# Folding latents into queries with a contraction over 128 rows instead of 64

## The chip, the core and the metric

The kernel runs on one core of a Trainium2 chip, as one program. Its engines are TensorE (PE; PEld is its weight load), VectorE (DVE), ScalarE (ACT), GpSimd (POOL) and SyncE (SP), which issues the transfers. They run side by side and wait for one another through semaphores. The metric is the time of one execution in microseconds (us) as the device measures it; the profile is of one more execution of the same program.

## The reference

A decoder of two layers over 2048 tokens of width 256: an attention, a mixture of eight experts, a second attention and a gated feed-forward part, each behind a layer norm and added to its input. The change lies in the second attention. It has 16 heads and works through latents of 64 numbers per token, one for queries and one for keys and values:

```python
kv_c = _linear(x, d_kv_w, d_kv_b)            # 64 per token
k_c  = _linear(kv_c, u_k_w, u_k_b)           # 16 heads x 128
k_r  = rope(_linear(kv_c, qr_w, qr_b))       # 16 heads x 64
v    = _linear(kv_c, u_v_w, u_v_b)
q_c_lat = _linear(x, d_q_w, d_q_b)           # 64 per token
q_c  = _linear(q_c_lat, u_q_w, u_q_b)
q_r  = rope(_linear(q_c_lat, qr_w, qr_b))
scores = concat(q_c, q_r) . concat(k_c, k_r) / sqrt(192)
probs  = softmax(scores)                     # no mask
out    = _linear(probs . v, out_w, out_b)
```

Because k_c is a product with the latent kv_c, a head's query can be folded: q_c . k_c = (q_lat · uq^T · uk) · kv_lat up to biases. The kernel scores a folded query of 64 numbers against the latent and a rotated part of 64 against the rotated key, 128 rows in all.

## The kernel before, in words

**Latents.** `lat_hi` and `lat_lo` hold the latents of all tokens, 128 rows by 2048 columns: rows 0 to 63 (`rotary`) the query latents, rows 64 to 127 (`latent`) the key and value latents. Nearly every matrix in this part is kept as a rounded part (`_hi`) and its rest (`_lo`), and a product is made of three: rest by high, high by rest, high by high.

**Preparation (`prepare`, up to 786 us).** TensorE forms the 16 fold matrices uq^T·uk of 64 by 64. ScalarE writes them to `fold_hi` (L1268) and VectorE their rests to `fold_lo` (L1172). Both tiles have 17 slots of 64 columns; slot 0 is zero (L1158), slot 1 + h is head h. GpSimd clears parts of `kv16` and `kvs` (L1287 to L1290), then waits for the latents and copies their lower half into the key tiles (L1300), and places the first head's weights (`place_weights`, L1054). A barrier of all engines ends the preparation.

**Pieces (`project`).** Queries and keys of the next head are made in twelve pieces while the present head runs, one behind the scores of each of its first twelve tiles. Pieces go in threes, one three for each 512 tokens. The first two (kind 0 and 1, "rotary pieces") use `wr_hi` and `wr_lo`, weights of 128 rows, and give the two halves of the rotation for queries and keys at once. The third (kind 2, "fold piece") multiplies slots h and h + 1 of the fold tiles with the query latents alone, 64 rows. The slot below lands in rows 0 to 63 of the bank, which nobody reads; head h's folded query lands in rows 64 to 127. All pieces of the loop write the same bank, psPb. VectorE takes the rotary pieces (`rotate`, L1630), ScalarE the fold piece (`fold`, L1811). GpSimd adds the two halves up to `whole` and `whole_k` (`add_up`, L1944), in the tile of the fold piece, as soon as the first subtraction of that tile is done, and takes rests of queries and keys in the two tiles after (L1953, L1960).

**The loop over 256 tiles.** A tile is one head by 128 queries; its 2048 keys are done in two halves g. The order on each engine is written out by hand:

- TensorE: scores of tile n + 1, both halves (twelve products, L1500 to L1502), the piece if there is one, the context of tile n - 2 (32 products, L1517 and L1518), and, if tile n - 9 is in an odd head, its output product (five, L1553).
- VectorE: the minimum of each half (L1645), the shift (L1653), a rotation, the reciprocal for tile n - 2 (L1671), and the two subtractions prob - high of 128 by 1024 (`low`, L1661). Of these, the minimum of half 0 of the next tile stands ahead of the first subtraction, and the reciprocal ahead of the second. The reciprocal waits for the output product too, where there is one.
- ScalarE: the exponential (L1840) and the cast to the high part (L1850) of each half, the scaling of the context (L1859), the output's copy (L1874), the fold piece and the roundings.
- GpSimd: besides the pieces, splits the context (`split`, L1974 to L1978) and adds outputs (L1989). Most of it waits for the end of a subtraction on VectorE.
- SyncE issues a DMA transpose of each half's two parts, as soon as its subtraction is done, for TensorE's context.

The functions that the change touches follow, with what calls them.

Of the kernel before, what the change touches and what calls it, by code (L numbers as in the profile page):

```python
# [6 lines left out]
F32 = mybir.dt.float32  # L7
BF16 = mybir.dt.bfloat16
F16 = mybir.dt.float16
F32R = mybir.dt.float32r  # L10
ACT = mybir.ActivationFunctionType
ALU = mybir.AluOpType
AX_X = mybir.AxisListType.X

P = 128
# [29 lines left out]
def decoder_two_layers(nc, x_in, wq0, bq0, wk0, bk0, wv, bv, wout, bout, rwT, ewT, eb3, c_pick,  # L45
# [5 lines left out]
    NH, HD = 16, 16  # L51
    E, O = 8, D
    EO = E * O
    C, DH = 64, 128
# [3 lines left out]
    pe, dve, act, pool, sp = nc.tensor, nc.vector, nc.scalar, nc.gpsimd, nc.sync  # L58
    top = ExitStack()

    def sb(ctx, name, shape, dt=F32, side=None):
        return ctx.enter_context(nc.sbuf_tensor(name, shape, dt, side=side))
# [951 lines left out]
    def second_attention():  # L1014
# [10 lines left out]
        for b in range(2):  # L1025
            k_hi.append(sb(L, f"k_hi{b}", [P, T], F32R))
            k_lo.append(sb(L, f"k_lo{b}", [P, T], F32R))
        fold_hi = sb(L, "fold_hi", [C, 1 + NH, C], F32R)
        fold_lo = sb(L, "fold_lo", [C, 1 + NH, C], F32R)
        KW, ONE, REST = 2 * C + 2, C, C + 2  # L1030
        kv16 = sb(L, "kv16", [P, NT, KW], F16)
        BT_all = sb(L, "BT", [P, 3, NH // 2, D], BF16)
# [25 lines left out]
        def prepare():  # L1058
# [84 lines left out]
            def vector():  # L1143
# [11 lines left out]
                for w in (*wr_hi, *wr_lo):  # L1155
                    dve.tensor_scalar(w[:, :], ident[:, :], 0.0, None, ALU.mult)
                for w in (fold_hi, fold_lo):
                    ins = dve.tensor_scalar(w[:, 0, :], ident[0:C, 0:C], 0.0, None, ALU.mult)  # L1158
                ins.then_inc(filled, 1)
                dve.wait_ge(root_ready, 1)  # L1160
                dve.reciprocal(rstd[:, :], rstd[:, :]).then_inc(dve_step.sem, 1)
# [7 lines left out]
                def fold_rest(g):  # L1169
                    heads = slice(1 + 8 * g, 9 + 8 * g)  # L1170
                    dve.wait_ge(fold_high, g + 1)
                    dve.scalar_tensor_tensor(out=fold_lo[:, heads, :], in0=six[4 + g][0:C, :].rearrange("p (h c) -> p h c", c=C),  # L1172
                                             scalar=-SCALE, in1=fold_hi[:, heads, :].bitcast(F32), op0=ALU.mult,
                                             op1=ALU.subtract).then_inc(fold_low, 1)

                def take_turned(j):
# [59 lines left out]
            def scalar():  # L1236
                act.wait_ge(scale_ready, 1)
                act.activation(top_kv[latent, NB:NB + 1], scale_col[latent, 0:1], ACT.Sqrt)
                act.wait_ge(second_loaded, SECOND_LOADS)
                for r in range(2):  # L1240
                    act.activation(qr_hi[r][:, :, :], qr_s[r][:, :, :], ACT.Copy, scale=scale_col[:, 0:1]).then_inc(qr_high, 1)
                for g in range(8):
                    m, odd = divmod(g, 2)
                    act.wait_ge(bt_ready, g + 1)
                    act.copy(BTf[odd * C:(odd + 1) * C, 2 * m:2 * m + 2, :],
                             six[g % 4][0:C, :].rearrange("p (s n) -> p s n", n=D)).then_inc(bt_taken, 1)
                    if g == 5:
                        act.wait_ge(var_ready, 1)
                        act.activation(rstd[:, :], rstd[:, :], ACT.Sqrt).then_inc(root_ready, 1)
                act.wait_ge(mean_ready, 1)  # L1250
                for t in range(1, NT, 2):
                    act.activation(hC[:, t, :], x2[:, t, :], ACT.Identity, bias=minus_mean[:, t:t + 1],
                                   scale=rstd[:, t:t + 1]).then_inc(rows_a, 1)

                def take_turned(j):
                    act.wait_ge(turned, 2 * j + 2)
                    act.copy(hCT[:, 1, j * BANK:(j + 1) * BANK], six[2 * (j % 2) + 1]).then_inc(turned_a, 1)

                def latent_high(j):
                    cols = slice(j * BANK, (j + 1) * BANK)  # L1260
                    act.wait_ge(lat_ready, j + 1)
                    act.activation(lat_hi[:, cols], six[4 + j % 2], ACT.Identity, bias=blat_s[:, 0:1]).then_inc(lat_high, 1)
                    act.activation(kvs[latent, cols], six[4 + j % 2][latent, :], ACT.Identity,
                                   bias=blat_s[latent, 0:1]).then_inc(lat_kv, 1)

                for g in range(2):
                    act.wait_ge(fold_ready, g + 1)
                    act.activation(fold_hi[:, 1 + 8 * g:9 + 8 * g, :], six[4 + g][0:C, :].rearrange("p (h c) -> p h c", c=C),  # L1268
                                   ACT.Copy, scale=-SCALE).then_inc(fold_high, 1)
                take_turned(0)  # L1270
                for j in range(NB):
                    if j + 1 < NB:
                        take_turned(j + 1)
                    if j == 0:
                        act.wait_ge(bt_taken, 8)
                        act.copy(BT[0], BTf).then_inc(bt_high, 1)
                    latent_high(j)
                    if j == 2:
                        act.wait_ge(bt_rest, 1)
                        act.copy(BT[1], BTr).then_inc(bt_mid, 1)  # L1280
                for g in range(NB):
                    act.wait_ge(kv_ready, g + 1)
                    act.copy(kv16[:, PER * g:PER * (g + 1), 0:C],
                             six[g].rearrange("p (m c) -> p m c", c=P)[:, :, C:2 * C]).then_inc(kv_high, 1)

            def gpsimd():
                pool.memset(kv16[:, :, ONE:ONE + 1], 1.0)  # L1287
                pool.memset(kv16[:, :, ONE + 1:REST], 0.0).then_inc(pool_step.sem, 1)
                pool.wait_ge(pool_step.sem, pool_step.next())
                pool.memset(kvs[rotary, :], 0.0).then_inc(cleared, 1)  # L1290
                pool.wait_ge(cleared, 1)
                for j in range(NB):
                    cols = slice(j * BANK, (j + 1) * BANK)
                    pool.wait_ge(lat_high, j + 1)
                    pool.wait_ge(lat_low, j + 1)
                    for b in range(2):
                        for dst, src in ((k_hi[b], lat_hi), (k_lo[b], lat_lo)):
                            if pool_step.n:
                                pool.wait_ge(pool_step.sem, pool_step.n)
                            pool.tensor_copy(dst[latent, cols], src[latent, cols].bitcast(F32)).then_inc(pool_step.sem, 1)  # L1300
                            pool_step.next()
                pool.wait_ge(pool_step.sem, pool_step.n)
                pool.wait_ge(filled, 1)
                pool.wait_ge(qr_low, 2)
                place_weights(0)
# [147 lines left out]
        def tensor():  # L1453
            def project(head, piece):
# [15 lines left out]
                    pe.matmul(bank, wr_hi[kind][:, :], lat_hi[:, cols], start=False, stop=True).then_inc(piece_ready, 1)  # L1470
                else:
                    fl2, fh2 = (w[:, head:head + 2, :].rearrange("p a n -> p (a n)") for w in (fold_lo, fold_hi))
                    pe.matmul(bank, fl2, lat_hi[0:C, cols], start=True, stop=False)  # L1473
                    pe.matmul(bank, fh2, lat_lo[0:C, cols], start=False, stop=False)
                    pe.matmul(bank, fh2, lat_hi[0:C, cols], start=False, stop=True).then_inc(piece_ready, 1)

            def scores(n, g):
                if n >= TILES:
# [700 lines left out]
```

## Time and profile before

| | |
|---|---|
| three timed executions, us | 2445.79, 2440.64, 2439.83; median 2440.64 |
| the profiled execution, us | 2438.56, its span 2437.2 |
| mean granted TensorE clock | 0.978 of full speed |
| busy share of the span | PE 90%, PEld 65%, DVE 86%, ACT 75%, POOL 45% |

Busy shares are means over four parts of the program with different limits. TensorE's products are pipelined and their ends are modelled, so how fast TensorE goes is read from the distance between starts, not from a product's length. A row of the order of time has the start, the length, the engine, the line, the operation, the tile written and the tiles read, the shape, and in brackets the idle time ahead of it and what ended that. "64*128" is the part of the TensorE array used, rows contracted by columns written. Waits name the engine that came last; idle time of an engine that is not on the chain costs nothing.

### The profile page before, as it was taken

Reading aid. Unit: us, or ns where it says so; the run is one execution under the profiler, and the core shown is the slowest. Engines: PE = TensorE matmul, PEld = TensorE weight load, DVE = VectorE, ACT = ScalarE, POOL = GpSimd, SP = SyncE. Lnnn points to the kernel's source line nnn. Section 1 sums busy time; section 2 is a strip of 40 time slices with the busy share of each in tenths; the row PEclk is TensorE's granted clock in tenths of the full one; section 3 lists DMA queues with packets and bytes.
Section 4 is the critical chain, followed back from the end, with each engine's and each line's share of the span. In section 5 each row is a group of like instructions: output and inputs, shape, how many; then the busy total and the mean of one; then the engine's idle time right before and its main releaser. Section 6 shows DMA issues by size and latency. Waiting matters only on the chain.

```text
span 2437.2 us, 50592 instructions
## 1 busy us (share of the span) xinstructions
PE 2195.6 (90%) x18456; PEld 1584.9 (65%) x18544; DVE 2099.6 (86%) x3122; ACT 1821.8 (75%) x2608; POOL 1100.1 (45%) x1464
## 2 busy tenths in 40 slices
PE   4888888869998899999999999999999999988899
PEld 2444444446665567777777777777777777766687
DVE  6888888869996999999999999999999999987421
ACT  4877777735555789889888888888888888877311
POOL 3312111102224577657667667657666666622200
PEclk9999999979998899999999999999999999999899
DMA  3000000040000699999999999999999999999000
GB/s 130 1 2 2 2 1 2 2 109 10 1 1 1 115 189 199 197 194 196 193 195 196 192 197 196 195 196 196 196 198 197 191 200 198 200 193 196 22 18 18
DMA packets 1119318, 300.69 MB, mean 123 GB/s; under 512 B 1107232, under 2 KB 1116416, under 8 KB 1118208
## 3 DMA queue, kind: packets, MB, share of 16 engines
q1 hardware_dynamic: 1116224, 295.21, 70.0%
q8 instruction: 150, 2.46, 0.4%
q10 hardware_dynamic: 2848, 2.23, 0.3%
q14 instruction: 96, 0.79, 0.1%
HBM read 18.45 MB, written 2.10 MB: 8 GB/s over the span
## 4 chain that ended last, share of the span: by engine, by line
PE 28%; DVE 22%; issue 6%; DMA 6%; ACT 5%; POOL 1%; SPq 0%; DVEq 0%; ACTq 0%; POOLq 0%
DVE lows L1645 10%; DVE parts L1661 9%; DMA partsT<-parts 6%; PE psOb L1517 4%; PE psS L1500 4%; PE psS L1597 4%; PE psS L1502 3%; PE psS L1501 3%; ACT prob L1840 2%; PE psOb L1518 2%; PE psOb L1553 2%; ACT parts L1850 2%; PE psOb L1617 1%; PE psPb L1617 1%; PE psPb L1473 1%
## 5 line engine op out<-in xcount | busy, mean ns | idle before, releaser
L1661 DVE TENSOR_TENSOR parts<-prob,parts 128x1024 f16<-128x1024 f32 x512 | 672.0, 1312 | 24.1 <-ACT parts L1850 22.7
L1840 ACT ACTIVATE prob<-psS,shift 128x1024 f32<-128x1024 f32 x512 | 574.5, 1122 | 136.4 <-DVE shift L1653 132.9
L1645 DVE TENSOR_REDUCE lows<-psS 128x1 f32<-128x1024 f32 x512 | 622.1, 1215 | 5.8 <-PE psS L1502 5.1
L1850 ACT CAST parts<-prob 128x1024 f16<-128x1024 f32 x512 | 537.4, 1050 | 32.5 <-DMA partsT<-parts 28.9
L1500 PE MATMUL psS<-k_hi,q_lo 128*128 128x512 f32 x1024 | 446.3, 436 | 78.3 <-ACT prob L1840 71.1
L1517 PEld LDWEIGHTS psOb<-kv,partsT 128*128 128x128 f16 x4096 | 356.2, 97 | 98.9 <-issue 74.8
L1517 PE MATMUL psOb<-kv,partsT 128*128 128x130 f16 x4096 | 397.1, 221 | 19.7 <-DMA partsT<-parts 19.3
L1502 PE MATMUL psS<-k_hi,q_hi 128*128 128x512 f32 x1024 | 407.5, 398 | 0.0
L1501 PE MATMUL psS<-k_lo,q_hi 128*128 128x512 f32 x1024 | 405.3, 396 | 0.0
L1518 PE MATMUL psOb<-kv,partsT 128*128 128x66 f16 x4096 | 386.9, 192 | 0.0
L1518 PEld LDWEIGHTS psOb<-kv,partsT 128*128 128x128 f16 x4096 | 360.0, 98 | 1.0 <-issue 1.0
L599 ACT ACTIVATE PT<-psS 128x1024 bf16<-128x1024 f32 (+1 forms) x320 | 277.8, 899 | 61.3 <-PE psS L400 37.6
L1500 PEld LDWEIGHTS psS<-k_hi,q_lo 128*128 128x128 f32 x1024 | 193.9, 189 | 184.6 <-ACT prob L1840 149.7
L1974 POOL TENSOR_TENSOR both_sums<-both_sums 128x64 f32<-128x64 f32 x256 | 180.3, 704 | 166.8 <-DVE parts L1661 138.3
L1502 PEld LDWEIGHTS psS<-k_hi,q_hi 128*128 128x128 f32 x1024 | 193.6, 189 | 46.1
L1501 PEld LDWEIGHTS psS<-k_lo,q_hi 128*128 128x128 f32 x1024 | 195.1, 191 | 25.7
L656 POOL TENSOR_TENSOR qB<-nmT,blocks 32x512 bf16<-32x512 bf16 x64 | 73.4, 1147 | 300.5 <-DVE qB L507 297.9
L491 DVE TENSOR_REDUCE pm<-psT 128x1 f32<-128x512 f32 (+3 forms) x256 | 156.4, 611 | 35.5 <-PE psT L374 23.4
L400 PE MATMUL psS<-qB,kT 128*128 128x512 bf16 (+3 forms) x600 | 168.3, 347 | 17.6 <-ACT PT L599 15.5
L491 DVE TENSOR_REDUCE pm<-psU 128x1 f32<-128x512 f32 (+2 forms) x255 | 149.8, 587 | 23.9 <-PE psU L374 11.5
L1978 POOL TENSOR_TENSOR ctxp<-both_sums,ctxp 128x64 f16<-128x64 f32 x256 | 146.0, 570 | 20.4
L1944 POOL TENSOR_TENSOR whole<-rot 64x512 f32<-64x512 f32 x64 | 82.5, 1290 | 133.9 <-DVE parts L1661 127.4
(293 smaller groups left out, 3952.3 us busy)
## 6 DMA issues: line engine op xcount, KB each, us to landing
partsT<-parts SPq DMA_TRANSPOSE x512, 4.9
ef<-in_ewT SPq DMA_DIRECT2D x1, 2048.0 KB, 10.0
rf<-in_rwT SPq DMA_DIRECT2D x1, 2048.0 KB, 10.2
outw_s<-in_outwT SPq DMA_DIRECT2D x1, 2048.0 KB, 8.5
trig<-in_trig SPq DMA_DIRECT2D x2, 1024.0 KB, 11.1
out_x<-ot SPq DMA_DIRECT2D x16, 128.0 KB, 1.7
wug<-in_wupT SPq DMA_DIRECT2D x4, 256.0 KB, 3.7
wug<-in_wgateT SPq DMA_DIRECT2D x4, 256.0 KB, 3.8
```

The source lines that it names most:

```text
L491: dve.tensor_reduce(pm[:, h, r, j:j + 1], max_banks[max_place[n["max"]]][:, 0:w], AX_X, ALU.max).then_inc(max_taken, 1)
L599: act.activation(PT[:, h, first:first + width], psS[:, x * BANK:x * BANK + width], ACT.Exp).then_inc(exp_done, 1)
L1500: pe.matmul(bank, q_lo[:, slot, q], k_hi[b][:, k], start=True, stop=False)
L1501: pe.matmul(bank, q_hi[:, slot, q], k_lo[b][:, k], start=False, stop=False)
L1502: ins = pe.matmul(bank, q_hi[:, slot, q], k_hi[b][:, k], start=False, stop=True)
L1517: pe.matmul(psO[:, 0:KW], partsT[:, s, 0, m, :], kv16[:, block, :], start=(block == 0), stop=False)
L1518: ins = pe.matmul(psO[:, 0:REST], partsT[:, s, 1, m, :], kv16[:, block, 0:REST], start=False, stop=(block == NT - 1))
L1645: dve.tensor_reduce(lows[:, n % 2, g:g + 1], psS[:, (2 * n + g) % 3, :], AX_X, ALU.min).then_inc(half_min, 1)
L1661: dve.tensor_tensor(parts[:, s, 1, :], prob[:, g, :], parts[:, s, 0, :], ALU.subtract).then_inc(low_done, 1)
L1840: act.activation(prob[:, g, :], psS[:, (2 * n + g) % 3, :], ACT.Exp, bias=shift[:, n % 2:n % 2 + 1], scale=-1.0).then_inc(exp_done, 1)
L1850: act.copy(parts[:, s, 0, :], prob[:, g, :]).then_inc(high_done, 1)
L1974: pool.tensor_tensor(mean, mean, both_sums[:, n % 2, 1, :], ALU.add).then_inc(ctx_split, 1)
```

## The change

`fold_hi` and `fold_lo` get 128 rows instead of 64. What was written to them is written to rows 0 to 63 as before. GpSimd fills rows 64 to 127 with zeros, copied from the rows of `kvs` that it has just cleared, before it waits for the latents. The three products of a fold piece contract over all 128 rows of the latents; the key and value latents meet zeros.

```diff
-        fold_hi = sb(L, "fold_hi", [C, 1 + NH, C], F32R)
-        fold_lo = sb(L, "fold_lo", [C, 1 + NH, C], F32R)
+        fold_hi = sb(L, "fold_hi", [P, 1 + NH, C], F32R)
+        fold_lo = sb(L, "fold_lo", [P, 1 + NH, C], F32R)
...
-                    ins = dve.tensor_scalar(w[:, 0, :], ident[0:C, 0:C], 0.0, None, ALU.mult)
+                    ins = dve.tensor_scalar(w[0:C, 0, :], ident[0:C, 0:C], 0.0, None, ALU.mult)
...
-                    dve.scalar_tensor_tensor(out=fold_lo[:, heads, :], in0=six[4 + g][0:C, :].rearrange("p (h c) -> p h c", c=C),
-                                             scalar=-SCALE, in1=fold_hi[:, heads, :].bitcast(F32), op0=ALU.mult,
+                    dve.scalar_tensor_tensor(out=fold_lo[0:C, heads, :], in0=six[4 + g][0:C, :].rearrange("p (h c) -> p h c", c=C),
+                                             scalar=-SCALE, in1=fold_hi[0:C, heads, :].bitcast(F32), op0=ALU.mult,
...
-                    act.activation(fold_hi[:, 1 + 8 * g:9 + 8 * g, :], six[4 + g][0:C, :].rearrange("p (h c) -> p h c", c=C),
+                    act.activation(fold_hi[0:C, 1 + 8 * g:9 + 8 * g, :], six[4 + g][0:C, :].rearrange("p (h c) -> p h c", c=C),
...
                 pool.memset(kvs[rotary, :], 0.0).then_inc(cleared, 1)
                 pool.wait_ge(cleared, 1)
+                for w in (fold_hi, fold_lo):
+                    pool.tensor_copy(w[latent, :, :].rearrange("p a n -> p (a n)"), kvs[rotary, 0:(1 + NH) * C]).then_inc(pool_step.sem, 1)
+                    pool.wait_ge(pool_step.sem, pool_step.next())
...
-                    pe.matmul(bank, fl2, lat_hi[0:C, cols], start=True, stop=False)
-                    pe.matmul(bank, fh2, lat_lo[0:C, cols], start=False, stop=False)
-                    pe.matmul(bank, fh2, lat_hi[0:C, cols], start=False, stop=True).then_inc(piece_ready, 1)
+                    pe.matmul(bank, fl2, lat_hi[:, cols], start=True, stop=False)
+                    pe.matmul(bank, fh2, lat_lo[:, cols], start=False, stop=False)
+                    pe.matmul(bank, fh2, lat_hi[:, cols], start=False, stop=True).then_inc(piece_ready, 1)
```

## Rows read from the trace of the kernel before

**Rows 1.** Chain of waits, 806 to 2240 us: shares by line.
```profile
by line: DVE lows L1645 17.3%; DVE parts L1661 15.7%; issue 10.0%; DMA partsT<-parts 9.8%; PE psS L1500 6.7%; PE psOb L1517 6.7%; PE psS L1502 5.5%; PE psS L1501 5.4%; ACT prob L1840 3.4%; PE psOb L1518 3.2%; PE psOb L1553 2.8%; ACT parts L
```

**Rows 2.** Busy us (instructions) of PE, PEld, DVE, ACT, POOL; clock; DMA share; GB/s.
```profile
1463.00:1479.10 16.10, 15.76 (x142) 12.04 (x141) 15.99 (x21) 14.58 (x19) 11.34 (x13) 1.00 1.16 201
1556.00:1573.70 17.70, 16.97 (x161) 13.42 (x158) 17.28 (x21) 15.72 (x22) 12.52 (x16) 1.00 1.12 192
```

**Rows 3.** Instructions of line 1473, the first product of a fold piece: ns min/median/max.
```profile
L1473 PE MATMUL psPb<-lat_hi,fold_lo x60: 493/497/502, 823.6 to 2125.9; 64*128 64x512 f32 x60
```

**Rows 4.** Order of time, head 8, a fold tile with an output and the next.
```profile
1554.41 0.40 PE L1502 MATMUL psS<-k_hi,q_hi 128*128 128x512 f32 x1
...
1554.74 0.50 PE L1473 MATMUL psPb<-lat_hi,fold_lo 64*128 64x512 f32 x1
...
1555.07 0.39 PE L1474 MATMUL psPb<-lat_lo,fold_hi 64*128 64x512 f32 x1
...
1555.63 0.23 PE L1517 MATMUL psOb<-kv,partsT 128*128 128x130 f16 x1
...
1557.61 1.28 POOL L1944 TENSOR_TENSOR whole_k<-rot 64x512 f32<-64x512 f32 x1
...
1557.83 0.17 DVE L1671 RECIPROCAL rden<-psOb 128x1 f32<-128x1 f32 x1 [0.32 <-PE psOb L1553]
...
1557.92 2.06 DVE L1661 TENSOR_TENSOR parts<-prob,parts 128x1024 f16<-128x1024 f32 x1
...
1559.17 1.05 ACT L1850 CAST parts<-prob 128x1024 f16<-128x1024 f32 x1
...
1560.14 0.40 PE L1502 MATMUL psS<-k_hi,q_hi 128*128 128x512 f32 x1
...
1560.92 0.72 POOL L1989 TENSOR_TENSOR x<-x,part 128x256 f32<-128x256 f32 x1
...
1561.04 1.69 DVE L1661 TENSOR_TENSOR parts<-prob,parts 128x1024 f16<-128x1024 f32 x1
...
1561.08 0.23 PE L1517 MATMUL psOb<-kv,partsT 128*128 128x130 f16 x1
```

**Rows 5.** VectorE's waits: us in total, times, longest.
```profile
DVE rden L1671 <- PE psOb L1553: 19.8, 30, 2.8
```

**Rows 6.** Order of time, head 7, a fold tile without an output.
```profile
1465.87 1.22 DVE L1661 TENSOR_TENSOR parts<-prob,parts 128x1024 f16<-128x1024 f32 x1
...
1466.02 2.22 POOL L1944 TENSOR_TENSOR whole_k<-rot 64x512 f32<-64x512 f32 x1
```

**Rows 7.** Nearly equal starts on GpSimd and VectorE, order of time; line 1054's instructions.
```profile
826.34 1.29 POOL L1944 TENSOR_TENSOR whole_k<-rot 64x512 f32<-64x512 f32 x1
...
826.39 2.32 DVE L1661 TENSOR_TENSOR parts<-prob,parts 128x1024 f16<-128x1024 f32 x1
...
1250.74 1.33 POOL L1054 CAST wr_lo<-qr_lo 64x64 fp32r<-64x64 f32 x1
1250.77 1.21 DVE L1661 TENSOR_TENSOR parts<-prob,parts 128x1024 f16<-128x1024 f32 x1
...
L1054 POOL CAST wr_lo<-qr_lo x64: 229/235/1332, 782.5 to 2053.0; 64x64 fp32r<-64x64 f32 x64
```

**Rows 8.** The same two instructions in head 2 and head 5, order of time.
```profile
1038.75 1.29 POOL L1944 TENSOR_TENSOR whole_k<-rot 64x512 f32<-64x512 f32 x1
...
1039.08 2.05 DVE L1661 TENSOR_TENSOR parts<-prob,parts 128x1024 f16<-128x1024 f32 x1
...
1320.67 1.29 POOL L1944 TENSOR_TENSOR whole_k<-rot 64x512 f32<-64x512 f32 x1
...
1321.06 1.99 DVE L1661 TENSOR_TENSOR parts<-prob,parts 128x1024 f16<-128x1024 f32 x1
```

**Rows 9.** GpSimd in the preparation, order of time.
```profile
763.57 0.61 POOL L1300 CAST k_hi<-lat_hi 64x512 fp32r<-64x512 f32 x1 [19.80 <-DVE lat_lo L1183]
764.24 1.60 POOL L1300 CAST k_lo<-lat_lo 64x512 fp32r<-64x512 f32 x1
```

## The prediction

> **What bounds the kernel now.** I read the chain of waits first, then the busy time by stretch, then the order of time inside single tiles. The change touches only the second attention (806 to 2240 us) and what prepares it. In that stretch the chain runs through VectorE most of all (its minima, L1645, 17.3%; its subtractions, L1661, 15.7%), then through TensorE's line groups, each of a few per cent, and the DMA transposes (9.8%) [rows 1]. So no single engine is the bound, and the busy times say why: three tiles of an odd head without output products last 16.1 us, with VectorE busy for 15.99; three tiles of an even head with them last 17.7, with VectorE busy 17.28 and TensorE 16.97 [rows 2]. The first kind is VectorE's alone. In the second both engines are nearly full and each waits for the other. What a shorter stretch on TensorE is worth must therefore be read tile by tile.
>
> **What the change removes.** A head needs twelve pieces for the next one: eight rotary pieces (128 rows contracted) and four fold pieces (64 rows: "64*128" in the rows). There are 15 heads of fold pieces inside the loop, 60 pieces [rows 3], and four more ahead of it. In head 8 the last score product before a fold piece starts at 1554.41 and the first context product after it at 1555.63: 1.22 us. Around a rotary piece of equally many columns the same distance is 1560.14 to 1561.08: 0.94 us [rows 4]. The difference is where the shape of the tile changes: 0.33 us from the last score product to the first fold product (1554.41 to 1554.74), where a rotary piece has 0.94 / 4 = 0.235 for each of its four steps, 0.33 again to the second fold product (1555.07), and the rest on the way back. With 128 rows the fold piece is the rotary piece with other operands, so I take 0.94 for it: 0.28 us less for each of 64 pieces, 18 us of TensorE in all. Bounds: 0.00 if the extra belongs to the operands and not to the shape, 0.28 if all of it goes. I take 0.28, since the rotary row is the same instruction in the same place.
>
> **Where those 18 us lie on the path.** A fold piece stands between the scores and the context of a tile; behind the context stands the output product (L1553) in half of the tiles: in the first nine of even heads from head 2 on, and the last seven of odd heads. That gives 28 fold pieces with an output behind them (pieces 2, 5, 8 of the seven even heads, piece 11 of seven odd ones) and 32 without. VectorE's reciprocal (L1671) waits for the output product and the subtraction L1661 stands behind it in VectorE's queue. Waits of that kind: 30, 19.8 us in total [rows 5], 0.32 us in the tile shown [rows 4].
> In the 32 others VectorE does not wait for TensorE: the second subtraction of such a tile starts at 1465.87 with no idle time ahead of it, and it is the stretch of 15.99 in 16.1 [rows 2, 6]. There I count nothing; ScalarE gets its piece earlier, and then waits for VectorE's shift as before.
>
> **The 28, step by step.** Their reciprocal would come 0.28 us earlier, which by itself is 28 x 0.28 = 7.9 us. But the subtraction behind it competes with GpSimd. In the tile shown GpSimd starts the addition of the keys (whole_k, L1944) at 1557.61 for 1.28 us; the subtraction starts at 1557.92, 0.31 later, and takes 2.06 instead of 1.22, ending about 1.09 after GpSimd is done [rows 4, 6]. So its end is set by GpSimd, whose start hangs on the subtraction before, not on TensorE. Coming 0.28 sooner, still behind GpSimd's start, ends at the same moment and gains nothing. Coming ahead, it takes 1.22 and GpSimd waits: in the tile without output the subtraction started 0.15 ahead of the same addition, took 1.22, and the addition took 2.22 [rows 6]. How close is decided? GpSimd 0.05 ahead won (2.32 for the subtraction); 0.03 ahead it lost (1.33 for a copy that otherwise takes 0.23, 1.21 for the subtraction) [rows 7]. So VectorE takes the port if the gap is under about 0.32 us before the change (0.28 plus 0.04).
> The gaps of the 28, from the two starts in each tile: nine are 0.12 to 0.31 (the one shown, 0.31, is the widest of them); four are 0.33, as at 1038.75 and 1039.08; six of the seven piece-11 tiles 0.38 to 0.39, as at 1320.67 and 1321.06 [rows 8]; six are wider still; in the last three VectorE is held much longer by a late DMA transpose, with no such collision. So nine should change hands, four are on the edge, the rest should gain nothing.
> The Trainium skill (SBUF — State Buffer, "SBUF: two separate sides") says that VectorE instructions with two SBUF inputs and GpSimd instructions take a shared port pair as an exclusive lock: whichever starts first has it for the whole instruction. The rows agree on the blocking, but in them a recorded lead of 0.03 us was not enough to have it. By the rule read strictly the lead of 0.03 would have been enough, and the first rival below would be the forecast.
>
> **The worth of one change of hands.** In the tile shown the subtraction would end at 1557.92 - 0.28 + 1.22 = 1558.86 instead of 1559.98: 1.12 us, the upper bound. Not all is kept. The next subtraction (1561.04) needs ScalarE's cast, which ends at 1559.17 + 1.05 = 1560.22 and stands behind an exponential that starts as before; it can start at 1560.30, 0.74 earlier. GpSimd, whose addition now ends about a microsecond later, is then likely still busy with the addition L1989 or the queries' rest in one of the next subtractions, a meeting like that at 1560.92 and 1561.04, where 1.69 instead of 1.22 was paid [rows 4]. Lower bound: 0.28, if another meeting eats all but TensorE's own part. I take 0.65, near the 0.74, with a little off for that meeting.
>
> **The additions.** GpSimd makes the zero rows: two copies of 64 x 1088, after its memsets. A copy of 64 x 512 took 0.61 us alone and 1.60 beside VectorE, so by columns two copies take 2 x 1088/512 of that, 2.6 to 6.8 us. GpSimd is idle for 19.80 us right there, until 763.57 [rows 9]. That covers them; without it they would cost their own length. Whether they slow VectorE meanwhile the rows don't show: between 0 and 6.8 us, and I take 0, since VectorE's work there, statistics and copies, mostly has one input. VectorE's and ScalarE's edits only name the first 64 rows. The weights' loads stay beside the products, as for the rotary pieces. Each copy is waited for by GpSimd itself, and behind them stand only the copies of L1300, which start at 763.57. The four pieces ahead of the loop share their time with VectorE's rotations: 0 to 4 x 0.28 = 1.1; I take 0.4.
>
> **Sum.** 9 x 0.65 + half of 4 x 0.65 + 0.4 = 5.9 + 1.3 + 0.4 = 7.6 us. Against the profiled execution's 2438.56 (span 2437.2 and 1.4 around it) that is 2431.0. The median of the timed runs is 2440.64, 2.1 above the profiled one, so I forecast 2433.
>
> **Rivals.**
> GpSimd keeps the port. If any lead decides, only tiles whose gap is at most the 0.28 saved change hands, five of the nine; if the saving is a little smaller, none: 0.4 to 0.4 + 5 x 0.65 = 3.7 us gained, 2437 to 2440. For it: the lead of 0.05 that won, and 19 gaps of 0.29 or more. Against: the lead of 0.03 that lost [rows 7].
> The whole cover is TensorE's. The earlier product makes VectorE win nearly everywhere, since a tile that has changed hands moves the next ones too: 28 x 0.28 + 0.4 = 8.3 up to 28 x 0.65 + 0.4 = 18.6 us, 2422 to 2432. For it: the waits of [rows 5] are nearly all fold tiles. Against: the gaps of 0.38 and above.
> Slower. GpSimd, blocked in the 9 to 13 tiles, runs its splitting and rests a microsecond later and meets later subtractions. A meeting costs 0.47 (1.69 against 1.22) to 0.84 (2.06 against 1.22) [rows 4, 6]. It decides once a changed tile causes more than 1.12 / 0.84 = 1.3 new meetings at the dearer price; with two in each of 13 tiles it is 13 x (1.68 - 1.12) = 7.3, less 0.4: about 2448. Against it: without output products GpSimd is blocked in the same way and the three tiles still take only 16.1 us.
> The change doing nothing on TensorE (the step stays at 1.22) gives 2441; it has no more than a small part of the first rival's chance.
>
> **Chances.** Forecast 0.40, GpSimd keeps the port 0.28, nearly everywhere 0.22, slower 0.10. A measurement of this kernel can tell about 0.3%, 7.3 us, from no change. The forecast case (9 to 13 tiles, 6.2 to 8.9 us) lies on that line, half of it beyond: 0.20, with 0.22 from the third case 0.42 faster. Slower by so much: 0.06, some half of that case. The remaining 0.52 is within. Likeliest case's own range 2431 to 2435. Range 2424 to 2443: down into the third case, up over the first rival and the mild part of the slower one.
>
> **What would show it.** Right: rows of L1473 to L1475 at 128*128, first start-to-start 0.23, the distance from the last score product to the first context product 0.94; in piece-5 and piece-8 tiles of even heads subtractions of 1.22 with the keys' addition at 2.2 or more; piece-11 tiles unchanged at about 1.99. Wrong: the distance at 1.22; all 28 still at 1.7 to 2.1; more long subtractions elsewhere than before; or VectorE slower near 745 us.

## The result, and the profile after

The kernel after takes 2436.41 us (median of 22 runs) against 2439.64 for the kernel before (22 runs beside them). The ratio is 0.9986 [0.998, 0.9991]: 3.2 us faster, 0.13%. Forecast were 2433, a range of 2424 to 2443, and "within 0.3%" as the likeliest outcome. The profiled execution took 2435.60 (span 2434.3), 3.0 under that of before. Behind line 1291 the lines of the kernel have moved by three: the subtraction is now L1664, the addition of the keys L1947, the fold products L1476 to L1478.

The products themselves. Line 1476 by form (ns min/median/max), to be held against [rows 3]; then head 8, tile 5, to be held against [rows 4]:

```profile
L1476 PE MATMUL psPb<-lat_hi,fold_lo x60: 387/393/398, 824.0 to 2124.0; 128*128 128x512 f32 x60
```

```profile
1552.54 0.39 PE L1505 MATMUL psS<-k_hi,q_hi 128*128 128x512 f32 x1
...
1552.77 0.40 PE L1476 MATMUL psPb<-lat_hi,fold_lo 128*128 128x512 f32 x1
...
1553.00 0.39 PE L1477 MATMUL psPb<-lat_lo,fold_hi 128*128 128x512 f32 x1
...
1553.23 0.40 PE L1478 MATMUL psPb<-lat_hi,fold_hi 128*128 128x512 f32 x1
...
1553.47 0.23 PE L1520 MATMUL psOb<-kv,partsT 128*128 128x130 f16 x1
...
1555.67 0.17 DVE L1674 RECIPROCAL rden<-psOb 128x1 f32<-128x1 f32 x1
1555.76 1.21 DVE L1664 TENSOR_TENSOR parts<-prob,parts 128x1024 f16<-128x1024 f32 x1
1555.80 2.32 POOL L1947 TENSOR_TENSOR whole_k<-rot 64x512 f32<-64x512 f32 x1
...
1557.36 1.05 ACT L1853 CAST parts<-prob 128x1024 f16<-128x1024 f32 x1
...
1558.44 1.23 DVE L1664 TENSOR_TENSOR parts<-prob,parts 128x1024 f16<-128x1024 f32 x1 [0.21 <-ACT parts L1853]
```

From the last score product (1552.54) to the first context product (1553.47) it is 0.93 us, where it was 1.22. Over all 60 pieces the medians are 0.929 and 1.221: 0.29 us saved in each. The reciprocal no longer waits, the subtraction starts 0.04 ahead of GpSimd, takes 1.21 instead of 2.06, and GpSimd's addition takes 2.32 instead of 1.28. The next subtraction, which needs ScalarE's cast, follows after 2.68 us (1555.76 to 1558.44) instead of 3.12 [rows 4], and takes 1.23 instead of 1.69. This tile has changed hands. The two tiles of [rows 8], head 2, tile 8, and head 5, tile 11, in the order of time; the first has changed hands, the second has not:

```profile
1038.59 1.21 DVE L1664 TENSOR_TENSOR parts<-prob,parts 128x1024 f16<-128x1024 f32 x1
1038.64 2.32 POOL L1947 TENSOR_TENSOR whole_k<-rot 64x512 f32<-64x512 f32 x1
...
1319.94 1.29 POOL L1947 TENSOR_TENSOR whole_k<-rot 64x512 f32<-64x512 f32 x1
1320.04 2.28 DVE L1664 TENSOR_TENSOR parts<-prob,parts 128x1024 f16<-128x1024 f32 x1
```

In the second the gap shrank from 0.39 to 0.10, the subtraction is 0.29 longer (1.99 to 2.28), and it ends where it would have ended: TensorE's 0.29 us turned into waiting for GpSimd, as the prediction said of piece 11.

The wait of the reciprocal for the output product [rows 5], the chain by line from 806 to 2240 us [rows 1], and GpSimd in the preparation with the two new copies [rows 9]:

```profile
DVE rden L1674 <- PE psOb L1556: 13.2, 14, 2.8
```

```profile
by line: DVE lows L1648 19.5%; DVE parts L1664 18.9%; issue 14.4%; DMA partsT<-parts 12.6%; ACT parts L1853 4.7%; PE psOb L1520 4.1%; PE psS L1503 3.7%; PE psS L1505 3.1%; PE psS L1504 3.1%; PE psOb L1556 2.5%; PE psOb L1521 2.0%; ACT prob 
```

```profile
743.95 1.80 POOL L1290 MEMSET kvs<- 64x2048 f32 x1
745.81 1.09 POOL L1293 CAST fold_hi<-kvs 64x1088 fp32r<-64x1088 f32 x1
746.96 1.09 POOL L1293 CAST fold_lo<-kvs 64x1088 fp32r<-64x1088 f32 x1
764.09 0.61 POOL L1303 CAST k_hi<-lat_hi 64x512 fp32r<-64x512 f32 x1 [16.04 <-ACT lat_hi L1262]
```

The waits have fallen from 30 to 14, TensorE's part of the chain has shrunk (its scores, L1500 and L1503, from 6.7 to 3.7%), and VectorE's and the DMA transposes' have grown. Each copy took 1.09 us, and behind them GpSimd still idles for 16.04. Three tiles of an odd head last 16.1 us as before [rows 2].

Of the 28 fold tiles with an output, seven changed hands: head and tile 2-8, 4-5, 6-5, 7-11, 8-5, 10-8, 12-5 (a subtraction of 1.20 to 1.21 us where it had been 1.83 to 2.10). Of the 32 without an output one did: tile 2 of head 0, the first two lines of [rows 7], where GpSimd had been 0.05 ahead (2.32 before, 1.21 after). Yet the time that all 512 subtractions spend above 1.21 us hardly moved: 53.1 us before, 51.9 after. That is the question for the experiments: a tile that changes hands saves its own collision, so where does the sum come back?

### The profile page after: what moved, and what is told of

Read it like the earlier page. It is cut to its first block, busy times and chain, and to the rows that moved or that the text cites. A ratio compares the mean times of both kernels' runs of the same rounds, so it can differ in the third digit from the quotient of the medians.

```text
span 2434.3 us, 50682 instructions
## 1 busy us (share of the span) xinstructions
PE 2184.2 (90%) x18544; PEld 1588.1 (65%) x18544; DVE 2098.9 (86%) x3122; ACT 1823.4 (75%) x2608; POOL 1115.7 (46%) x1466
## 4 chain that ended last, share of the span: by engine, by line
DVE 25%; PE 20%; issue 9%; DMA 7%; ACT 5%; POOL 1%; SPq 0%; DVEq 0%; ACTq 0%; POOLq 0%
DVE lows L1648 11%; DVE parts L1664 11%; DMA partsT<-parts 7%; PE psS L1600 4%; ACT parts L1853 3%; PE psOb L1520 3%; PE psS L1503 2%; PE psS L1505 2%; PE psS L1504 2%; PE psOb L1556 1%; PE psOb L1521 1%; PE psOb L1620 1%; PE psPb L1620 1%; ACT prob L1843 1%; DVE shift L1656 1%
## 5 line engine op out<-in xcount | busy, mean ns | idle before, releaser
L1664 DVE TENSOR_TENSOR parts<-prob,parts 128x1024 f16<-128x1024 f32 x512 | 670.8, 1310 | 27.0 <-ACT parts L1853 24.3
L1503 PE MATMUL psS<-k_hi,q_lo 128*128 128x512 f32 x1024 | 446.4, 436 | 87.9 <-ACT prob L1843 81.1
L1503 PEld LDWEIGHTS psS<-k_hi,q_lo 128*128 128x128 f32 x1024 | 193.4, 189 | 197.3 <-ACT prob L1843 162.8
L400 PE MATMUL psS<-qB,kT 128*128 128x512 bf16 (+3 forms) x640 | 178.5, 350 | 12.3 <-ACT PT L599 12.3
L1947 POOL TENSOR_TENSOR whole<-rot 64x512 f32<-64x512 f32 x64 | 82.8, 1294 | 132.3 <-DVE parts L1664 125.9
L1981 POOL TENSOR_TENSOR ctxp<-both_sums,ctxp 128x64 f16<-128x64 f32 x256 | 133.9, 523 | 20.5
```

The source lines that it names most:

```text
L1503: pe.matmul(bank, q_lo[:, slot, q], k_hi[b][:, k], start=True, stop=False)
L1664: dve.tensor_tensor(parts[:, s, 1, :], prob[:, g, :], parts[:, s, 0, :], ALU.subtract).then_inc(low_done, 1)
```

## The experiments

Distances are medians of the 60 pieces from the last score product to the first context product. A median after a slash is that of the kernel before in the same runs.

**The zeros alone.** The wide tiles and their copies, with the products on 64 rows as before:

```diff
-                    pe.matmul(bank, fl2, lat_hi[:, cols], start=True, stop=False)
+                    pe.matmul(bank, fl2[0:C, :], lat_hi[0:C, cols], start=True, stop=False)
```
(and so the other two).

> The fold tiles get 128 rows and GpSimd its two zero copies, but the three fold products still contract 64 rows. My theory (the gain is TensorE's shape change, the copies are hidden): the time of before, within 0.1%, last score product to first context product 1.22 us, the 28 collisions as before. Rival (moving GpSimd's work or the tiles' place in memory changes the time): 2 to 7 us slower or faster than before.

Measured: 2440.09 / 2438.71 us, ratio 1.0008 [0.9999, 1.0016], distance 1.219. The forecast of this run holds: the copies and the larger tiles cost nothing that can be measured, and since the kernel after differs from this one in the shape of the products alone, the gain is that of the shape.

**Only the first product on 64 rows.** The kernel after with the first line of that diff alone.

> The changed kernel with the first of the three fold products back at 64 rows, the other two at 128. Theory (each change of shape costs about 0.1 us, no matter which product): 0.33 us into the first product, 0.33 into the second, then 0.235 and 0.24, in all about 1.13. Rival (the 64 rows themselves are slow): only the first product's own distance grows, in all about 1.02. Time between before and after either way.

Measured: 2460.24 us (one run; before 2438.71), distance 1.323. Both parts of the expectation were wrong, and this run taught most. The same odd-head tile as in [rows 6] (head 7, tile 5), order of time:

```profile
1475.64 0.40 PE L1505 MATMUL psS<-k_hi,q_hi 128*128 128x512 f32 x1
...
1475.96 0.49 PE L1476 MATMUL psPb<-lat_hi,fold_lo 64*128 64x512 f32 x1
...
1476.39 0.50 PE L1477 MATMUL psPb<-lat_lo,fold_hi 128*128 128x512 f32 x1
...
1476.72 0.40 PE L1478 MATMUL psPb<-lat_hi,fold_hi 128*128 128x512 f32 x1
...
1477.15 0.68 ACT L1814 ACTIVATE whole<-psPb,beta 64x512 f32<-64x512 f32 x1 [0.64 <-PE psPb L1478]
...
1478.90 1.29 POOL L1947 TENSOR_TENSOR whole_k<-rot 64x512 f32<-64x512 f32 x1
...
1478.94 2.33 DVE L1664 TENSOR_TENSOR parts<-prob,parts 128x1024 f16<-128x1024 f32 x1 [0.15 <-ACT parts L1853]
```

The step into the 64-row product costs 0.32, the step out of it between two fold products 0.43, the next 0.33. So a mixed piece is dearer than one of 64 rows throughout (0.33, 0.34, 0.23, 0.33; there, too, the step right behind the change is a long one). The Trainium skill (TensorEngine Tiling (Array Packing), "Key Properties") says that changing the tiling mode drains TensorE, and gives no price; the trace agrees, with 0.1 to 0.2 us more than 0.23 in the step at each change, and 0.1 more in the step right behind the change where that is again a fold product.

The last product now starts 1.08 us behind the last score product, where it was 0.90 before:

```profile
1462.75 0.40 PE L1502 MATMUL psS<-k_hi,q_hi 128*128 128x512 f32 x1
...
1463.65 0.39 PE L1475 MATMUL psPb<-lat_hi,fold_hi 64*128 64x512 f32 x1
```

ScalarE's fold waits for it 0.64 us, and ScalarE's cast stands behind the fold. Here are ScalarE's rows of that tile before and after, the time in brackets being idle:

```profile
1464.09 0.68 ACT L1811 ACTIVATE whole<-psPb,beta 64x512 f32<-64x512 f32 x1 [0.45 <-PE psPb L1475]
1464.79 1.05 ACT L1850 CAST parts<-prob 128x1024 f16<-128x1024 f32 x1
1465.87 1.11 ACT L1840 ACTIVATE prob<-psS,shift 128x1024 f32<-128x1024 f32 x1
```

```profile
1462.67 0.68 ACT L1814 ACTIVATE whole<-psPb,beta 64x512 f32<-64x512 f32 x1 [0.25 <-PE psPb L1478]
1463.38 1.05 ACT L1853 CAST parts<-prob 128x1024 f16<-128x1024 f32 x1
1464.65 1.11 ACT L1843 ACTIVATE prob<-psS,shift 128x1024 f32<-128x1024 f32 x1 [0.23 <-DVE shift L1656]
```

Before, the cast ended at 1465.84 and the subtraction that needs it started at 1465.87 [rows 6]: 0.03 us of room. The change widened that room (the cast ends at 1464.43, the subtraction starts at 1464.60), which gains nothing, since VectorE was not waiting; ScalarE waits 0.23 for the shift instead. With only the first product at 64 rows the cast ends at 1478.91, VectorE starts 0.04 behind GpSimd, and pays 2.33. In all 32 fold tiles without output the subtraction is now long; before it was one, after none. The kernel before stood at the edge of a loss of 21 us.

**GpSimd's addition moved behind the second subtraction.** In the kernel before and in the kernel after, so that the two can't meet in the fold tile:

```diff
                     if side:
+                        pool.wait_ge(low_done, 2 * n + 2)
```

> The kernel before, but GpSimd's addition of the keys (whole_k) waits for the second subtraction of its tile. Theory (that addition sets the subtraction's end): the second subtraction of the 28 fold tiles with an output takes 1.2 instead of 1.7 to 2.1 us, the next tile starts 0.6 to 0.8 us earlier at first, half of that is given back at the next meeting, so 28 x 0.4 = 11 us faster (5 to 18). Rival (VectorE is bound by TensorE there): the time of before within 2 us.

> The changed kernel with the same late addition. Theory (the port ate what TensorE saved): without the collision the 0.29 us are worth something in most of the 28 tiles, so 4 to 8 us less than the kernel before with the late addition, more than the 3 us that the change was worth by itself. Rival (the DMA transposes or ScalarE take the rest): 0 to 3 us less, the same worth as before or smaller.

Measured: 2443.85 / 2438.71, ratio 1.0021 [1.0011, 1.0031], and 2439.84, 1.0009 [1.0, 1.0018]. The expected 11 us did not come; the kernel before is 5 us slower so, which neither alternative had. The change is worth 4.0 us between the two, at the lower end of the 4 to 8 expected, and the intervals don't tell that from its own 3.2. The meeting in the fold tile is gone in both (median of the 28: 1.21 us), but the next tile's second subtraction takes 2.10 and 2.09 in place of 1.21. Subtractions above 1.21 us sum to 55.7 and 52.9 us, where they were 53.1 and 51.9. Moving GpSimd's work relocates a meeting; it does not remove it.

**A fold piece of other length, without any change of shape.** One and two extra first products in the kernel after (written over at once), and one product left out (the rest of the weights by the high latents is then missing in the folded queries):

```diff
+                    pe.matmul(bank, fl2, lat_hi[:, cols], start=True, stop=True)
                     pe.matmul(bank, fl2, lat_hi[:, cols], start=True, stop=False)
```
```diff
-                    pe.matmul(bank, fl2, lat_hi[:, cols], start=True, stop=False)
-                    pe.matmul(bank, fh2, lat_lo[:, cols], start=False, stop=False)
+                    pe.matmul(bank, fh2, lat_lo[:, cols], start=True, stop=False)
```

> The kernel after, with its first fold product done twice (the extra one is written over at once): a fold piece is four products of 128 rows, the shape never changes. Expected distance from the last score product to the first context product 0.93 + 0.235 = 1.16 us, 0.06 under the kernel before. Theory A (the change acts through TensorE's time in a fold piece and nothing else, and what that is worth is decided by the race between VectorE's subtraction and the keys' addition): nearly none of the seven tiles keeps its new order, and in the tiles without output VectorE stays first by the same margin as before: within 1.5 us of the kernel before, 2437 to 2441. Rival B (the gain comes from the missing changes of shape as such, or from the place of tiles in memory): it stays at the time after, 2436.

> The kernel after, with the first fold product done three times: distance 0.93 + 2 x 0.235 = 1.40 us, 0.18 more than before, without any change of shape. Theory A (as in after_plus1; in first_64 another 0.10 of TensorE's time lost VectorE the race in the tiles without output, at 1.2 us for a tile): at least as slow as first_64, 2458 to 2475, and the tiles of pieces 3, 6, 9 of odd heads have subtractions of about 2 us. Rival B (first_64 was slow by what a change of shape does elsewhere, to the weight loads behind it for instance, not by its time): 28 x 0.18 = 5 us over before at most, up to 2445.

> The kernel after without its first fold product (the rest of the fold weights times the high latents is left out of the folded queries): distance 0.93 - 0.235 = 0.70 us, 0.52 less than before. By the race, now every fold tile whose gap in the kernel before is under about 0.55 us can change hands, the seven of piece 11 (0.38) among them: some 15 to 20 of 28. Theory A with half of each given back at a later meeting (0.4 us kept for each, as in the seven measured): 6 to 8 us under before, 2431 to 2434. Rival (every further change of hands keeps its 0.65, or TensorE's own 0.52 counts in all 28): 14 us or more under before, 2425 or less. Rival (VectorE's port time is conserved whatever TensorE does): as after, 2436.

| | distance, us | time / before, us | ratio | short of 28 | long of 32 without output |
|---|---|---|---|---|---|
| one product less | 0.70 | 2436.03 / 2440.20 | 0.9981 [0.9972, 0.999] | 18 | 0 |
| after | 0.93 | 2436.41 / 2439.64 | 0.9986 [0.998, 0.9991] | 11 | 0 |
| one more | 1.16 | 2442.25 / 2440.20 | 1.0012 [1.0003, 1.002] | 2 | 3 |
| before | 1.22 | 2439.64 | 1 | 3 | 1 |
| two more | 1.38 | 2463.32 / 2440.20 | 1.0095 [1.0082, 1.0108] | 1 | 32 |

("Short" and "long" count second subtractions of fold tiles under 1.4 and over 1.6 us, in the profile. Of the 11 of after, three were short before, seven changed hands, and in 10-2 a transpose holds VectorE past the meeting.) The two ends behave quite differently. Two products more cost 23 us, by the same 32 tiles as in the mixed kernel, without any change of shape: what matters is when the piece is finished. Two more is what theory A expected. One more misses its range by a microsecond and has the time of before but for 2 us, whose cause stays open: its piece is 0.06 shorter as a whole, but its last product starts no sooner (ScalarE's fold waits 0.46 in that tile, 0.45 before). One product less makes 18 tiles short, cuts the time above 1.21 us to 42.7 us, 9 below after, and gains next to nothing on it, where theory A expected 3 to 5 us more. The time is that of the last rival, but its reason, conserved port time, is not what the 9 us show. The waits for the DMA transposes of the probabilities say why; first after, then one product less, whose lines are one lower, 806 to 2240 us (total, times, longest):

```profile
ACT parts L1853 <- DMA partsT<-parts: 32.1, 34, 2.6
PEld psOb L1520 <- DMA partsT<-parts: 28.8, 28, 4.2
```

```profile
ACT parts L1852 <- DMA partsT<-parts: 46.8, 55, 2.9
PEld psOb L1519 <- DMA partsT<-parts: 38.3, 39, 2.7
```

**Halved transposes.** To test that, before, after and "one product less" with half the bytes in each transpose (the low part of the probabilities is left out of the context):

```diff
-                sp.dma_start_transpose(partsT[:, s, :, :, :].rearrange("p a m q -> p (a m) q"),
-                                       parts[:, s, :, :].rearrange("p a k -> p (a k)")).then_inc(landed[s], 16)
+                sp.dma_start_transpose(partsT[:, s, 0, :, :],
+                                       parts[:, s, 0, :]).then_inc(landed[s], 16)
...
-                    ins = pe.matmul(psO[:, 0:REST], partsT[:, s, 1, m, :], kv16[:, block, 0:REST],
+                    ins = pe.matmul(psO[:, 0:REST], partsT[:, s, 0, m, :], kv16[:, block, 0:REST],
```

> The kernel before, with each DMA transpose carrying only the high part of the probabilities (half the bytes; the low part is left out of the context, whose second product of each block reads the high part again): all engines do the same instructions. Base for the two beside it. The waits for transposes (ScalarE's cast 28.9 us, context products 19 to 24 us in the profile of before) should nearly go: 5 to 30 us under before. After in the same form is to be compared with it.

> The kernel after with the same halved transposes. Theory D (part of what the shorter fold pieces give is handed on to the DMA transposes, which were next to bound): the change is worth more here than the 3 us it was with full transposes, 5 to 12 us under before_half_dma. Rival P (it is given back at later meetings of VectorE and GpSimd, and DMA has no part in it): the same 3 us, 1 to 4 under before_half_dma.

> after_less1 with the halved transposes. With full ones its 18 changed tiles and 9 us fewer of long subtractions gave nothing against after, while ScalarE's waits for a transpose rose from 32 to 48 us. Theory D: with halved ones it is 6 to 10 us faster than after_half_dma. Rival P: within 2 us of after_half_dma.

Measured, before in the same runs being 2439.81: 2418.21 (0.9911 [0.9898, 0.9925]), 2416.21 (0.9898 [0.9884, 0.9911]) and 2401.03 (0.9843 [0.9829, 0.9856]). No wait for a transpose is left in the stretch. The change is worth 2.0 us by the medians and 3.2 by the profiled spans (2419.0 and 2415.8), as with full transposes and as rival P had it, so nothing shows a part of the DMA in it (four runs of each, whose spread is larger than the 2 us). The missing product is worth 15.2 us here and about 1 there (0.9986 and 0.9981), above the 6 to 10 of theory D: what goes beyond the change is taken by the transposes.

Without their jitter the loop repeats from head to head, and the bookkeeping can be read off. With halved transposes the second subtraction trails the keys' addition before by 0.39 to 0.42 us in tile 2 (0.65 in head 12), 0.25 to 0.28 in tiles 5 and 8, 0.38 to 0.39 in tile 11. After, tile 5 of all seven even heads changes hands and no other of the 28. Head 8, VectorE's subtractions and GpSimd, tiles 5 to 7, before and then after:

```profile
1555.63 1.29 POOL L1944 TENSOR_TENSOR whole_k<-rot 64x512 f32<-64x512 f32 x1
1555.91 2.10 DVE L1661 TENSOR_TENSOR parts<-prob,parts 128x1024 f16<-128x1024 f32 x1
...
1559.07 1.71 DVE L1661 TENSOR_TENSOR parts<-prob,parts 128x1024 f16<-128x1024 f32 x1
...
1562.81 1.21 DVE L1661 TENSOR_TENSOR parts<-prob,parts 128x1024 f16<-128x1024 f32 x1
...
1565.06 1.22 DVE L1661 TENSOR_TENSOR parts<-prob,parts 128x1024 f16<-128x1024 f32 x1
```

```profile
1554.08 1.20 DVE L1664 TENSOR_TENSOR parts<-prob,parts 128x1024 f16<-128x1024 f32 x1
1554.12 2.32 POOL L1947 TENSOR_TENSOR whole_k<-rot 64x512 f32<-64x512 f32 x1
...
1556.76 1.23 DVE L1664 TENSOR_TENSOR parts<-prob,parts 128x1024 f16<-128x1024 f32 x1 [0.20 <-ACT parts L1853]
...
1559.36 1.30 POOL L1956 TENSOR_TENSOR q_lo<-whole,q_hi 128x512 fp32r<-128x512 f32 x1
1560.02 1.72 DVE L1664 TENSOR_TENSOR parts<-prob,parts 128x1024 f16<-128x1024 f32 x1
...
1562.69 0.73 POOL L1992 TENSOR_TENSOR x<-x,part 128x256 f32<-128x256 f32 x1
1562.79 1.71 DVE L1664 TENSOR_TENSOR parts<-prob,parts 128x1024 f16<-128x1024 f32 x1
```

Before there are two long subtractions, 2.10 and 1.71. After, both are short, but the two behind them are 1.72 and 1.71: GpSimd, held for a microsecond, comes to the queries' rest (L1956) and the addition of the outputs (L1992) just when VectorE subtracts. From start to start of the tiles' first subtractions the differences are -0.78, +0.04, +0.49 and -0.12 us in tiles 5 to 8, within 0.02 in each of the seven heads: 0.37 stays of 0.78. Seven times that is 2.6; tile 2 of head 0 turns here too and gives 0.65, the small rest lies in all heads, and the loop starts 0.5 later in these two profiles. The spans differ by 3.2.

That also says why tile 8 does not turn. Its gap goes from 0.28 to 0.08 (0.26 to 0.10 in head 12), 0.2 and not 0.3: the first subtraction of that tile, which met GpSimd before, is 0.11 shorter after (1.33 to 1.22), and GpSimd's two additions, which wait for its end, start that much earlier against VectorE. With one product less all 28 turn (gaps of -0.06 to -0.07).

With full transposes the tiles that turn can be read in the same way, from start to start of the first subtractions, before against after. The four tiles 5 (4-5, 6-5, 8-5, 12-5) gain 0.65 to 0.78 at once and give back 0.42 to 0.49 two tiles later: 0.17 to 0.28 us is kept. The two tiles 8 (2-8, 10-8) gain 0.65 and 0.78 and keep 0.62 and 0.82. Behind a tile 8 only the queries' rest meets a subtraction (1757.95); in tile 10 of an even head there is no addition of outputs, and the next one is short:

```profile
1757.95 1.71 DVE L1664 TENSOR_TENSOR parts<-prob,parts 128x1024 f16<-128x1024 f32 x1
...
1760.72 1.21 DVE L1664 TENSOR_TENSOR parts<-prob,parts 128x1024 f16<-128x1024 f32 x1
```

With 0.66 for tile 2 of head 0 that makes 3.0 us, where the spans differ by 2.9. The rest (7-11 among late transposes, the other late transposes, a loop that starts 0.5 later) nearly cancels in these two profiles.

**The reciprocal behind the subtraction.** The kernel after, so that no subtraction stands behind a wait for the output product:

```diff
-                invert(n - 2)
                 if n == TILES - 4:
                     scale_signs()
                 low(n, 1)
+                invert(n - 2)
```

> The kernel after with VectorE's reciprocal for tile n - 2 behind the second subtraction of tile n instead of ahead of it, so that no subtraction waits for the output product. The meetings with the keys' addition in the 28 tiles should all go VectorE's way (low1 1.2, whole_k 2.2). If TensorE's lateness reached VectorE by that wait alone, the kernel gains some 28 x 0.4 = 11 us against before, 2426 to 2430; if ScalarE's scaling of the context, which needs the reciprocal and now gets it 1.2 us later, is late for the output product instead, it is as slow as before or slower, 2440 to 2450. I give these two equal chances.

Measured: 2523.27 / 2440.20, ratio 1.0343 [1.033, 1.0357]. The second alternative in kind, but 83 us in size where up to 10 were allowed. The meetings went the other way than expected, too: in all 28 tiles GpSimd starts 0.07 to 0.09 ahead and the subtraction takes 2.27 to 2.28. Two waits that were small in the kernel after, 806 to 2270 us:

```profile
DVE parts L1664 <- ACT parts L1853: 114.7, 303, 1.8
ACT both_sums L1862 <- DVE rden L1674: 90.2, 131, 1.3
```

ScalarE's scaling of the context waits 90 us for the reciprocal (1.3 in the kernel after); ScalarE's casts stand behind it, and VectorE waits 115 for them (24 in the kernel after).

**After once more.**

> The kernel after once more, for its profile: do the same seven tiles (the second subtractions of head and tile 2-8, 4-5, 6-5, 7-11, 8-5, 10-8, 12-5) change hands? If the race is decided by instruction order and fixed durations they do, all or nearly all; if by chance from run to run, about as many do, but others. Time within 2433 to 2440.

Measured: 2436.06 us, 8 of the 28 short. New against before are 2-8, 6-8, 8-5, 10-8 and 12-8; only 2-8, 8-5 and 10-8 are the same as in the first profile, so which tiles turn is not fixed by order and durations alone. With halved transposes all seven heads do the same; that the landing times of the full ones decide it is likely, but was not shown. Two of the five turned although GpSimd's recorded start was 0.02 ahead; 6-8:

```profile
1394.70 2.37 POOL L1947 TENSOR_TENSOR whole_k<-rot 64x512 f32<-64x512 f32 x1
1394.72 1.21 DVE L1664 TENSOR_TENSOR parts<-prob,parts 128x1024 f16<-128x1024 f32 x1
```

In three others (4-5, 4-8, 12-5) GpSimd was 0.03 ahead and won (2.34 to 2.35).

## Why the prediction was right, and where it was not

- The shape: right. The distance went from 1.22 to 0.93 us (forecast 0.94), and the zeros alone changed nothing.
- Nothing to gain in the 32 tiles without output: right for 31 of them, with ScalarE waiting for VectorE's shift instead, as said. Tile 2 of head 0, whose lines [rows 7] shows, turned and kept 0.66 us. And these tiles are not indifferent. TensorE's piece reaches VectorE there through ScalarE's fold and cast, with 0.03 us to spare. A piece finished 0.18 us later cost 21 us. The argument "VectorE does not wait for TensorE" had looked at one direction.
- Which tiles change hands: the count (nine, and half of four) was too high; seven in one profile, five in the other. By the rule "gap under 0.32" three of the nine and two of the four turned, and two outside (6-5 at 0.43, 7-11 at 0.55). The step that failed subtracts 0.28 from every gap of the kernel before, as if each tile stood alone. A tile behind one that has turned meets GpSimd in another phase. No tile of the first profile needed the allowance of 0.04, two of the second did (6-8 and 12-8, 0.02). GpSimd won every fold tile in which its recorded lead was 0.03 us or more; with 0.01 to 0.03 it won some and lost some. So the rule cited from the Trainium skill (SBUF — State Buffer, "SBUF: two separate sides"), first come first served, holds down to about 0.03; below that, and in the lines at 1250.74 of [rows 7], the recorded starts don't tell who comes first.
- The worth of one: 0.65 forecast, 0.65 to 0.78 gained at first (0.74 had been worked out). In tiles 8 it stays, 0.62 and 0.82; in tiles 5 only 0.17 to 0.28 (0.37 with halved transposes). The "little off for that meeting" was the term that was mis-sized, for tiles 5: behind them two subtractions take 1.7, and 0.42 to 0.49 is given back two tiles later. The prediction named the mechanism, in its last rival, and priced it at almost nothing.
- The copies: hidden, 2 x 1.09 us in 19.8 us of idle time. The 0.4 us ahead of the loop can't be seen: the first subtraction of the loop starts between 811 and 814 us in the profiles.
- The sum: about 3 us, for 7.6. 3.2 us lies in the range stated, but not by the forecast's sum. The time was that of the first rival (0.4 to 3.7), and only half for its reason: it had five tiles at 0.65, where there were seven of the 28, four of them at 0.2, and the tile of head 0, which it did not count. Two slips in the prediction's arithmetic change nothing: 28 x 0.28 is 7.8 and not 7.9, and 20 gaps, not 19, are 0.29 or more. The third case, "nearly everywhere", is what one product less shows once the transposes are out of the way.

## What to carry to other kernels

Where two engines exclude each other, price a shorter step by the sum of collisions over several tiles, not by the one that vanishes: here 0.4 to 0.5 of 0.65 to 0.78 us came back two tiles later where another instruction of GpSimd stood, and nothing where none did; and moving GpSimd's instruction moved the collision with it. Look at the margin on both sides before touching such a step: 0.3 us less on TensorE gave 3 us, a piece finished 0.2 us later cost 21 to 23. And when a further saving gives nothing, make the next suspect cheaper (here half the bytes of the transposes) and measure the saving again; it was about 1 us with whole ones and 15 with halved ones.

## What was not expected of the hardware

A single 64-row product between 128-row products costs more than three of them in a row (1.32 us in place of 1.22 from the last score product to the first context product; only the first place was tried): 0.43 us for the step from the 64-row product to the next one, where steps among 128-row products take 0.23. And the transposes, whose share of the chain was 10 to 13%, hold back some 20 us: with half the bytes in each, the kernel before falls from 2439.81 to 2418.21 with the same instructions on every engine.
